# Two-layer adaLN mixture of experts: the order of ScalarE's copies in the layer-1 logits loop, and the place of the first layer-1 weights

## The diff under test

In the loop, ACT copies the logits by expert of the pair before it copies the turned rows of the tile, and takes the sigmoid four tiles ahead after that copy instead of before. The first layer-1 weights (1 MB) are loaded after the third stored tile instead of the ninth, ACT rounds their two halves after tiles 6 and 7 instead of behind the loop, and POOL subtracts both halves before its other routing work instead of between and after it.

```diff
--- before.py
+++ after.py
@@ -484,7 +484,7 @@
                 sp.dma_start(hbuf[1][j * P:(j + 1) * P, 0:D], h_rows[:, j, :]).then_inc(s_hs[1], 16)
                 if j + 8 < NT:
                     load_x1(j + 8)
-                if j == NT - 8:
+                if j == 2:
                     load_w(0, 0, 0)
                 if j == NT - 6:
                     load_w(1, 1, 1)
@@ -696,15 +696,15 @@
                 g.tensor_tensor(half_of(wcl, p), half_of(wrw, p), half_of(wch, p).bitcast(F32), ALU.subtract)\
                  .then_inc(wl_sem, 1)
 
+            lo_w(w1c, f_wh1, f_wl1, 0, 0)
+            lo_w(w2c, f_wh2, f_wl2, 0, 0)
             token_terms(1)
             shifted(1, 0, NT // 2)
-            lo_w(w1c, f_wh1, f_wl1, 0, 0)
             shifted(2, NT // 2, NT)
             pl.wait_ge(s_ex, 7)
             g.tensor_tensor(prob[:, :, :], ex9[:, :, 0:E], rsm[:, :].unsqueeze(2).to_broadcast([P, NT, E]), ALU.mult)\
              .then_inc(s_cw, 1)
             token_terms(2)
-            lo_w(w2c, f_wh2, f_wl2, 0, 0)
             pl.wait_ge(s_hs[1], 16 * NT)
             pl.wait_ge(s_cws[1], 16)
             pl.wait_ge(s_idx, 2)
@@ -930,25 +930,25 @@
 
             for j in range(AHEAD):
                 sigmoid_x1(j)
+            def hi_w(half_of, wh_sem, c, p, n_in):
+
+                act.wait_ge(f_w[p], 16 * n_in)
+                s.activation(half_of(wch, p), half_of(wrw, p), ACT.Copy).then_inc(wh_sem, 1)
+
             for j in range(NT):
+                if j >= 3 and j % 2 == 1:
+                    by_expert((j - 3) // 2)
+                route_tile(j)
                 if j + AHEAD < NT:
                     sigmoid_x1(j + AHEAD)
-                route_tile(j)
-                if j >= 3 and j % 2 == 1:
-                    by_expert((j - 3) // 2)
+                if j == 6:
+                    hi_w(w1c, f_wh1, 0, 0, 1)
+                if j == 7:
+                    hi_w(w2c, f_wh2, 0, 0, 1)
             by_expert(NT // 2 - 1)
-
-
-            def hi_w(half_of, wh_sem, c, p, n_in):
-
-                act.wait_ge(f_w[p], 16 * n_in)
-                s.activation(half_of(wch, p), half_of(wrw, p), ACT.Copy).then_inc(wh_sem, 1)
-
-            hi_w(w1c, f_wh1, 0, 0, 1)
             s.preload_act_table_set("natural_log_exp_and_others")
             act.wait_ge(s_lx, 7)
             s.activation(ex9[:, :, 0:E], ex9[:, :, 0:E], ACT.Exp).then_inc(s_ex, 1)
-            hi_w(w2c, f_wh2, 0, 0, 1)
             act.wait_ge(s_sm, 1)
             s.activation(sm[:, :], sm[:, :], ACT.Ln).then_inc(s_ex, 1)
             act.wait_ge(s_ex, 6)
```

More of the change, by code:

```diff
@@ L932, in _ @@
                 sigmoid_x1(j)
-            for j in range(NT):
-                if j + AHEAD < NT:
-                    sigmoid_x1(j + AHEAD)
-                route_tile(j)
-                if j >= 3 and j % 2 == 1:
-                    by_expert((j - 3) // 2)
-            by_expert(NT // 2 - 1)
             def hi_w(half_of, wh_sem, c, p, n_in):
@@ L945, in hi_w @@
                 s.activation(half_of(wch, p), half_of(wrw, p), ACT.Copy).then_inc(wh_sem, 1)
-            hi_w(w1c, f_wh1, 0, 0, 1)
+            for j in range(NT):
+                if j >= 3 and j % 2 == 1:
+                    by_expert((j - 3) // 2)
+                route_tile(j)
+                if j + AHEAD < NT:
+                    sigmoid_x1(j + AHEAD)
+                if j == 6:
+                    hi_w(w1c, f_wh1, 0, 0, 1)
+                if j == 7:
+                    hi_w(w2c, f_wh2, 0, 0, 1)
+            by_expert(NT // 2 - 1)
             s.preload_act_table_set("natural_log_exp_and_others")
```

## The program it belongs to

```python
def layer1(x, ratio, gate_scale, Wg, w1, w2):       # S = 2048 rows, d = 512
    h = sigmoid(x) * ratio * gate_scale             # 2048 x 512
    probs = softmax(h @ Wg)                         # 2048 x 8, the router's logits
    gate_vals, expert = top_k(probs, 2)
    slot = rank of the row within its expert        # capacity 640 rows
    for e in range(8):                              # d_ff = 2048
        y[e] = relu(h[rows of e] @ w1[e]) @ w2[e]
    return x + sum over the two experts of gate_vals * y
```

## The kernel as it stood

| what | value |
|---|---|
| time, median of 3 runs | 1461.21 us (1458.08 to 1463.26) |
| the profiled execution's own time | 1465.84 us |
| its span | 1464.1 us |
| busy share of the span: PE, DVE, ACT, POOL | 87%, 46%, 38%, 56% |
| the loop at issue, first turned tile to last turned logits | 616.3 to 653.25 us |
| granted PE clock, 612 to 620, 624 to 650, 650 to 670 us | 0.50, 1.00, 0.68 |
| busy in 624 to 650 us: PE, ACT, DVE, POOL | 19.90, 13.30, 11.59, 0.41 us |

### One profiled run, no edit

The page is one execution under the profiler, slowest core; times in us unless marked ns, Lnnn a source line. Parts: engine busy times, 40 slices in busy tenths (PEclk is TensorE's granted clock), DMA queues, the critical chain, the costliest instruction groups (busy, mean ns, idle before and its releaser), DMA issues.

```text
span 1464.1 us, 21881 instructions
## 1 busy us (share of the span) xinstructions
PE 1271.1 (87%) x6017; PEld 1015.4 (69%) x6018; DVE 669.4 (46%) x1186; ACT 563.2 (38%) x1029; POOL 821.5 (56%) x589
## 2 busy tenths in 40 slices
PE   3998379999888889575999999999899999999892
PEld 1444267777777767335998998887778878788782
DVE  4999658878788884254113112223131221312220
ACT  6655433334243344342223223334353433433431
POOL 6995546677666765125334633745666365563652
PEclk9998589999999999796999999999999999999997
DMA  7453434545546554843222512624535253352432
GB/s 238 162 178 123 153 79 116 159 108 179 145 128 194 166 158 137 240 192 106 85 86 74 142 58 87 158 87 133 141 124 151 87 145 115 110 151 87 113 96 36
DMA packets 67897, 191.26 MB, mean 131 GB/s; under 512 B 10928, under 2 KB 19120, under 8 KB 57520
## 3 DMA queue, kind: packets, MB, share of 16 engines
q1 hardware_dynamic: 47600, 143.86, 29.0%
q0 software_dynamic: 17920, 42.28, 14.8%
q10 hardware_dynamic: 2304, 4.20, 0.7%
HBM read 253.34 MB, written 47.06 MB: 205 GB/s over the span
## 4 chain that ended last, share of the span: by engine, by line
PE 55%; POOL 12%; DMA 11%; issue 11%; DVE 5%; ACT 3%; DVEq 2%; ACTq 1%; POOLq 1%; SPq 0%
PE bank L1216 22%; PE bank L1286 21%; PE bank L1135 7%; DMA out<-yo,idx 4%; DMA rgu<-gu 4%; PE bank L1012 3%; DMA out<-yb,idx 2%; POOL A_ek L545 2%; POOL A_e L551 2%; POOL wdn L645 1%; POOL A_ekv L548 1%; POOL A_t L561 1%; POOL wcl L696 1%; PE bank L1025 1%; PE bank L1137 1%
## 5 line engine op out<-in xcount | busy, mean ns | idle before, releaser
L696 POOL TENSOR_TENSOR wcl<-wrw,wch 128x1024 fp32r<-128x1024 f32 x128 | 320.5, 2517 | 296.9 <-ACT wch L945 296.7
L1745 DVE SCALAR_TENSOR_TENSOR htl<-bank,hth 128x512 fp32r<-128x512 f32 (+1 forms) x256 | 131.0, 554 | 514.0 <-ACT hth L969 514.0
L969 ACT ACTIVATE hth<-bank 128x512 fp32r<-128x512 f32 (+1 forms) x256 | 111.8, 489 | 439.7 <-PE bank L1216 431.5
L1216 PE MATMUL bank<-XTh,wch 128*128 128x384 f32 (+2 forms) x640 | 227.5, 355 | 16.0 <-POOL wcl L696 9.4
L1216 PE MATMUL bank<-XTh,wcl 128*128 128x384 f32 (+2 forms) x640 | 223.8, 350 | 0.0
L1216 PE MATMUL bank<-XTl,wch 128*128 128x384 f32 (+2 forms) x640 | 223.4, 349 | 0.0
L1286 PE MATMUL bank<-wch,hth 128*128 128x512 f32 x500 | 196.8, 394 | 7.6 <-DVE bank L1767 4.3
L1286 PE MATMUL bank<-wch,htl 128*128 128x512 f32 x500 | 195.9, 392 | 0.0
L1286 PE MATMUL bank<-wcl,hth 128*128 128x512 f32 x500 | 195.5, 391 | 0.0
L1135 PE MATMUL bank<-wgu,xth 128*128 x592 | 171.9, 413 | 19.9 <-issue 12.0
L1135 PEld LDWEIGHTS bank<-wgu,xth 128*128 128x128 f32 x592 | 113.9, 197 | 49.0 <-issue 25.0
(11 more groups left out here) (243 smaller groups left out, 2036.1 us busy)
## 6 DMA issues: line engine op xcount, KB each, us to landing
rgu<-gu SPq DMA_DIRECT2D x42, 2048.0 KB
wrw<-wc SPq DMA_DIRECT2D x64, 1024.0 KB, 4.8
rdn<-dn SPq DMA_DIRECT2D x41, 1024.0 KB
A_kT<-fs_t SPq DMA_DIRECT2D x16, 256.0 KB, 3.0
sgT<-x_t SPq DMA_DIRECT2D x4, 1024.0 KB, 7.2
ek_d<-A_ek SPq DMA_DIRECT2D x16, 256.0 KB, 2.4
eu_d<-A_e SPq DMA_DIRECT2D x16, 256.0 KB, 2.7
hbuf<-h_rows SPq DMA_DIRECT2D x4, 1024.0 KB, 9.1
```

What stands on the lines that cost most here:

```text
L696: g.tensor_tensor(half_of(wcl, p), half_of(wrw, p), half_of(wch, p).bitcast(F32), ALU.subtract)\
L969: s.activation(hth[p][:, c:c + n], banks[h][:, 0:n], ACT.Relu).then_inc(f_hh, 1)
L1216: last = m.matmul(bank_[:, 0:n], w1c(w, wp)[:, k, sub * P:(sub + 1) * P], a[:, xp, k, c:c + n], start=(k == 0 and i == 0), stop=(k == KD - ...
L1745: v.scalar_tensor_tensor(htl[p][:, c:c + n], banks[h][:, 0:n], 0.0, hth[p][:, c:c + n].bitcast(F32), ALU.max, ALU.subtract).then_inc(f_hl, 1)
```

## Timing with the edit

The kernel now needs 0.89% less time.

| what | before | after |
|---|---|---|
| time, median of 5 runs | 1461.21 us (1457.79 to 1464.65) | 1449.12 us (1442.39 to 1452.00) |
| ratio, 95% interval | | 0.9911 [0.9889, 0.9934] |
| the profiled execution's own time | 1465.84 us | 1449.12 us |
| its span | 1464.1 us | 1447.2 us |

A forecast was written before the change was run, and what follows sets the result against it. TensorE's loop over 16 turned rows was taken to bound the kernel where the change acts. Gains of 4.7 + 1.6 + 0.2 = 6.5 us, of which 6 were kept, gave 1455 us, 1451 to 1460 in 8 of 10 cases.

The forecast's parts named there:

- the gap in the loop: TensorE's loop over turned rows: 0.93 us idle in each odd pass closes once ScalarE copies the logits by expert first.
- the loop's gain of 4.7 us: Loop up to VectorE's second pick: 5.6 us from gaps before pass 13, less 0.9 us, starts that pick 4.7 us sooner.
- six gaps of 0.93 us: Odd passes of the loop ahead of the ranks in pass 13: closing their gaps gives 5.6 us.
- 0.9 us for the conversions: Passes 6 to 9 of the loop: two weight conversions crowd ScalarE and give back an estimated 0.9 us.
- the cast: VectorE's second pick: without GpSimd's weight split beside it, the cast falls from 1.74 us towards 0.17, saving 1.57 us.
- 1.8 forecast: Second pick to gather: 1.6 us from the faster cast plus 0.2 us from the other split leaving GpSimd's queue.
- what follows is TensorE bound and unchanged: Everything behind the slot indices and the gather's issue: TensorE sets the time there, so no gain was counted.
- the 0.5 us kept back: VectorE's first pick: allowance for new collisions with the splits, lowering the 6.5 us sum to 6.
- the feared half clock: Denser loop at half clock: logits take twice 1.82 us in seven passes, 12.7 us more, ending near 1468 us; slower: chance 0.05.
- The range: Whole kernel's time: 1451 to 1460 us in 8 of 10 cases, around a forecast of 1455 us.

## Afterwards

### Why the prediction was right in kind and too small

**The main cause.** ScalarE now copies the logits before the turned rows, so TensorE no longer stands still for about 1 us in every pair of tiles of the loop; that is the larger part. The weights' new place saves the rest, behind the loop. From the first load of layer 1's x to the second hidden unit of its experts (called the window), the trace shows 74.77 us before and 65.88 after. With the order of the copies changed alone it is 68.60, with the weights moved alone 70.55. The time fell by 12.1 us (1461.21 to 1449.12), and by 11.2 in a second series, so the window accounts for most of it.

**Right: the gap in the loop.** The prediction said that TensorE stood still once in every two tiles, for 0.93 us, because ScalarE copied the turned rows before the logits. After the change the gap is gone: two tiles take 3.22 us against 4.23.

**Mis-sized: the loop's gain of 4.7 us.** It measured 5.77, from the first turned tile to the placing of the first half. It was built of six gaps of 0.93 us less 0.9 for the weight conversions inside the loop. An undisturbed pair of tiles saved 1.01 us, and the head of the loop, up to the first turned logits, 1.59. The sum left out that the sigmoid four tiles ahead moved behind the copy of the turned rows, so that the first copies no longer wait for a later load of x: with the sigmoid put back that head took 8.03 us, against 5.96 to 6.97 in four traces with it behind, and 7.94 to 9.18 in three with the whole old order. The head varies by about 1 us within such a group, so the size of its gain is rough. The 0.9 us for the conversions was too much: behind the head they cost 0.25 us in all (16.93 us for five pairs, against 16.68 with the order changed alone). One price was not foreseen: for the thirteenth tile TensorE waits for a tile of h that VectorE makes after its first pick, and this pair took 3.81 us in place of 3.22, with the order changed alone as well.

**Right: the cast.** It was said that a cast in VectorE's second pick of experts was held up by GpSimd's subtraction for a weight half (the split), and would fall from 1.74 to 0.17 us. It fell to 0.17, and with the order changed alone, where the split stays beside it, it took 1.94 us and ended 0.04 us after the split. By the Trainium skill's page "SBUF — State Buffer", section "SBUF: two separate sides", VectorE and GpSimd share a pair of SBUF ports; a GpSimd instruction, or one of certain VectorE instructions, holds it to its end while the other fully blocks. These rows agree: the cast ends with the split, within 0.04 us in three traces, while VectorE's index searches just ahead of it take 0.16 us each beside the same split as without it. From the second pick to the gather 1.72 us were saved, against 1.8 forecast.

**Wrong: "what follows is TensorE bound and unchanged".** The prediction put the stretch behind the indices at nothing. But the first gather of rows landed in 3.40 us instead of 5.57. Before, the second split ended at 667.09 us and freed the weight buffer, so the load of the next 1 MB of weights was issued at 667.30, 0.05 us after the gather began. After, the split is done in the loop and the load leaves at 647.75, 4.8 us ahead of the gather. With that load held back in the changed kernel until 0.36 us after the gather's start, the landing took 7.74 us, so a load beside the gather delays it; why by more than before stays open. Of the 2.17 us saved, 1.19 arrive at the second hidden unit: 0.37 are lost before the first product of the experts, where TensorE then waits 0.94 us for the second gather, and 0.61 in the first hidden unit, whose products ran at granted clock 0.50 for 3.99 us against 2.07. The Trainium skill's page "DMA: Bandwidth & Descriptors", section "Issuing engines are not separate DMA queues", says that transfers started by different engines run on the same 16 DMA engines and interleave. These traces agree: GpSimd's gather lands later beside SP's load, at a DMA share of 0.77 and 0.81 against 0.42.

**Wrong: the 0.5 us kept back** for splits that would slow VectorE's first pick. The first pick began at 626.46 us and the splits ended at 627.89, before its cast at 628.62, which took 0.17 us as before. A collision came one instruction ahead of the pick:

```profile
623.91 1.76 DVE L1710 SCALAR_TENSOR_TENSOR h_rows<-xin,gsc,rin 128x512 f32<-128x512 f32 x1 [1.46 <-ACT xin L929]
```

This tile of h took 1.76 us instead of 0.75. It was ready at 625.67, and TensorE turned it only at 628.76, so it cost nothing.

**It did not come: the feared half clock.** The prediction's way to a slower kernel was half clock in the denser loop. The granted clock from the first turned tile to the placing was 0.88 against 0.89.

**The range.** It ended 2 us above the time. Three misses of the same sign, 1.1 in the loop, 1.2 behind the gather and 0.5 kept back, make 2.8 us of the 6 us by which the forecast was short. The other 3.2 us of the measured 12.1 lie outside the window, where the change leaves the instructions as they were. The kernel before spreads over 10.6 us in 29 runs, and in a second series, with 11.2 us measured, the window differed by 10.2, which leaves 1.0 us. So part of the rest is likely spread; it is not settled.

### What to carry to other kernels

On an engine that runs in program order, put first the copy that another engine's next step waits for and whose input was ready first; a 0.36 us copy of the logits behind a 0.60 us copy of the turned rows cost 1 us per pair of tiles here. When work moves earlier on an engine off the critical path, ask which buffer it frees and which transfer then starts sooner: here that took a 1 MB load out of the way of a gather that everything waited for. Cut both traces at the same events and compare the stretches, for the part that a change leaves alone can differ by several microseconds between two executions.

### What the runs showed of the hardware

A cast of 16 elements a partition took 0.17 us alone and 1.74, 1.74 and 1.94 us beside a GpSimd subtraction of 2.33 us, in three executions. A VectorE multiplication over 512 elements a partition, 0.75 us alone, took 1.76 to 2.50 us beside such a subtraction, in five. From its start to its first turned row, a gather of rows took 3.40 to 3.60 us with no weight load issued beside it, in four executions; 5.54 to 5.61 with a 1 MB load issued 0.05 us behind its start, in three; and 7.74 with that load issued 0.36 us behind it, in one. Layer 0, the same instructions in every run, ended anywhere between 603.98 and 610.99 us in eight profiled executions, by the first load of x.
